# Windowed attention: one score product by key with maxima from transposed 32x32 blocks, in place of a second score product by query

### Which function is being tuned?

```python
x = x + _L0_attn_ref(_layernorm(x), Wq, Wk, Wv, Wo)
x = x + _L0_ffn_ref(_layernorm(x), w_router, w1, w2, bias)

def _L0_attn_ref(x, Wq, Wk, Wv, Wo):        # H = 16, D_H = 8, W = 64
    q = split_heads(x @ Wq)
    k = split_heads(x @ Wk)
    v = split_heads(x @ Wv)
    idx = jnp.arange(Lx)[:, None] + (jnp.arange(W) - (W - 1))[None, :]
    invalid = idx < 0
    idx = jnp.clip(idx, 0, Lx - 1)
    scores = jnp.einsum('bhld,bhlwd->bhlw', q, jnp.take(k, idx, axis=2)) * scale
    scores = jnp.where(invalid, -jnp.inf, scores)
    attn = jax.nn.softmax(scores, axis=-1)
    ctx = jnp.einsum('bhlw,bhlwd->bhld', attn, jnp.take(v, idx, axis=2))
    return ctx.transpose(0, 2, 1, 3).reshape(Bx, Lx, D_OUT) @ Wo
```

### What does the change do?

The scores are made once, by key (`fill`: mask, then 4 products), and left in the banks. VectorE takes maxima over the 32 keys of each block with a reduction whose input is transposed in 32x32 blocks (`part_max`); four products with the identity bring the four partial maxima of each query to the free axis (`maxima_T`); VectorE reduces those four, negates, splits the result into a bfloat16 high and low part, and spreads them into a block-diagonal bfloat16 operand (`shifts`). Two products with `ones` add that operand to the scores in the banks (`shifted`), and the exponential follows as before. `sT_ps` has two sets of two banks, one for each unit of a tile; `s_ps` and `picks` are gone. The order of the slots on TensorE, VectorE and ScalarE changes with it; some routing work moves among VectorE's fills.

```diff
         ident = sb("ident", [P, P])
         headmask = sb("headmask", [P, H])
         quadmask = sb("quadmask", [P, HQ])
-        onehot = sb("onehot", [P, 2, BLK], BF16)
+        onehot = sb("onehot", [P, BLK], BF16)
         window = sb("window", [P, 3, P], BF16)
-        picks = sb("picks", [P, 16 + 8, P], BF16)
-        moving = sb("moving", [P, 2, BLK], BF16)
+        groups = sb("groups", [P, 16], BF16)
+        lowrow = sb("lowrow", [P, 1])
         before = sb("before", [P, P], BF16)
         ones = sb("ones", [P, P], BF16)
...
         v_sb = sb("v_sb", [P, PAIRS, 4, HP, STRIP])
         qbd = [sb(f"qbd{i}", [P, 2, HQ, BLK]) for i in range(4)]
-        negmax = sb("negmax", [P, 2, 16])
-        negmax_hi = sb("negmax_hi", [P, 16], BF16)
+        kmax = sb("kmax", [P, 2, 2 * 16])
+        negmax = sb("negmax", [P, 32])
+        negmax_hi = sb("negmax_hi", [P, 32], BF16)
+        negmax_hl = sb("negmax_hl", [P, 32], BF16)
+        moving = sb("moving", [P, 2, 16, 32], BF16)
         probsT = sb("probsT", [P, 2, 2, 2, HQ, BLK])
         u_sb = sb("u_sb", [P, 4, P])
...
         y_sb = sb("y_sb", [P, 2, 4, D])
         hT = sb("hT", [P, 2, FC, 4 * P])
-        s_ps = ps("s_ps", [P, 2, 512])
-        sT_ps = ps("sT_ps", [P, 2, 512])
+        sT_ps = ps("sT_ps", [P, 2, 2, 512])
         u_ps = ps("u_ps", [P, 512])
         o_ps = ps("o_ps", [P, 512])
...
                 p = t // 2
                 pool.wait_ge(s_q_sb, n + 1)
                 if not early:
-                    pool.wait_ge(s_scoresT, 2 * g - 6)
+                    pool.wait_ge(s_fill, 2 * g - 6)
                 q = qT[:, p % 2, (t % 2) * P:(t % 2 + 1) * P].rearrange("p (b q) -> p b q", b=2)
                 heads = quadmask[:, :].unsqueeze(1).unsqueeze(3)
...
             def exps(g, gp):
                 act.wait_ge(s_scoresT, 2 * g + gp + 1)
                 nc.scalar.activation(probsT[:, gp].rearrange("p b k h q -> p (b k h q)"),
-                                     sT_ps[:, :, :].rearrange("p b c -> p (b c)"), ACT.Exp).then_inc(s_exp, 1)
+                                     sT_ps[:, gp].rearrange("p b c -> p (b c)"), ACT.Exp).then_inc(s_exp, 1)
             def weighted_out(g):
...
                 return nc.vector.tensor_copy(ln1[:, bass.ds(seq % 2, 1), 1, :].rearrange("p o t -> p (o t)"),
                                              rs_y[:, lo:lo + TILES])
-            def score_max(g, gp):
-                dve.wait_ge(s_scores, 2 * g + gp + 1)
-                nc.vector.tensor_reduce(negmax[:, 0, gp * 8:gp * 8 + 8],
-                                        s_ps[:, :, :].rearrange("p b (c j) -> p (b c) j", c=4),
-                                        AX.X, ALU.max, negate=True).then_inc(s_max, 1)
-            def low_part(g):
-                dve.wait_ge(s_max, 2 * g + 2)
-                nc.vector.tensor_copy(negmax_hi[:, :], negmax[:, 0, :]).then_inc(d_hi, 1)
-                dve.wait_ge(d_hi, g + 1)
-                nc.vector.tensor_tensor(out=negmax[:, 1, :], in0=negmax[:, 0, :], in1=negmax_hi[:, :],
-                                        op=ALU.subtract).then_inc(s_low, 1)
-            def maxima_out(g):
-                dve.wait_ge(s_maxT, g + 1)
-                nc.vector.tensor_copy(moving[0:STRIP, :, :].rearrange("p h q -> p (h q)"),
-                                      s_ps[0:STRIP, 0, 0:P]).then_inc(s_moving, 1)
+            def part_max(u):
+                dve.wait_ge(s_fill, u + 1)
+                nc.vector.tensor_reduce(kmax[:, u % 2, :], sT_ps[:, u % 2].rearrange("p b (c q) -> p (b c) q", q=32),
+                                        AX.X, ALU.max, apply_transpose=True).then_inc(s_kmax, 1)
+            def shifts(u):
+                dve.wait_ge(s_maxT, u + 1)
+                nc.vector.tensor_reduce(negmax[:, :], tail_ps[:, MAXIMA:MAXIMA + P].rearrange("p (k q) -> p q k", q=32),
+                                        AX.X, ALU.max, negate=True).then_inc(s_negmax, 1)
+                dve.wait_ge(s_negmax, u + 1)
+                nc.vector.tensor_copy(negmax_hi[:, :], negmax[:, :]).then_inc(d_hi, 1)
+                dve.wait_ge(d_hi, u + 1)
+                nc.vector.scalar_tensor_tensor(out=negmax_hl[:, :], in0=negmax_hi[:, :], scalar=lowrow[:, 0:1],
+                                               in1=negmax[:, :], op0=ALU.mult, op1=ALU.add).then_inc(d_hl, 1)
+                dve.wait_ge(d_hl, u + 1)
+                nc.vector.tensor_tensor(out=moving[:, u % 2, :, :],
+                                        in0=negmax_hl[:, :].unsqueeze(1).to_broadcast([P, 16, 32]),
+                                        in1=groups[:, :].unsqueeze(2).to_broadcast([P, 16, 32]),
+                                        op=ALU.mult).then_inc(s_moving, 1)
             def normalise(g):
                 dve.wait_ge(s_uT, g + 1)
@@ -791,18 +791,14 @@
             dve.wait_ge(c_pool, 7)
             nc.vector.tensor_reduce(quadmask[:, :], headmask[:, :].rearrange("p (g h) -> p h g", g=QUADS),
                                     AX.X, ALU.add)
-            for pair in (onehot, moving):
-                last = nc.vector.tensor_tensor(out=pair[:, :, :], in0=ident[:, 0:BLK].unsqueeze(1).to_broadcast([P, 2, BLK]),
-                                               in1=ident[:, BLK:P].unsqueeze(1).to_broadcast([P, 2, BLK]), op=ALU.add)
-            last.then_inc(c_dve, 1)
-            highs = ident[0:STRIP, 0:16]
-            lows = ident[0:STRIP, 16:32]
-            nc.vector.tensor_tensor(out=picks[0:STRIP, 0:16, :], in0=highs.unsqueeze(2).to_broadcast([STRIP, 16, P]),
-                                    in1=lows.unsqueeze(2).to_broadcast([STRIP, 16, P]), op=ALU.add)
-            for i in range(4):
-                nc.vector.tensor_tensor(out=picks[0:STRIP, 16 + 2 * i:18 + 2 * i, :],
-                                        in0=highs[:, 4 * i:4 * i + 2].unsqueeze(2).to_broadcast([STRIP, 2, P]),
-                                        in1=lows[:, 4 * i:4 * i + 2].unsqueeze(2).to_broadcast([STRIP, 2, P]), op=ALU.add)
+            nc.vector.tensor_tensor(out=onehot[:, :], in0=ident[:, 0:BLK], in1=ident[:, BLK:P],
+                                    op=ALU.add).then_inc(c_dve, 1)
+            for b in range(2):
+                half = slice(b * HALF, (b + 1) * HALF)
+                nc.vector.tensor_reduce(groups[half, :], ident[half, half].rearrange("p (s h c) -> p h c s", s=2, h=2)[:, b, :, :],
+                                        AX.X, ALU.max)
+            nc.vector.tensor_reduce(lowrow[:, :], ident[:, :].rearrange("p (b h c) -> p h b c", b=2, h=2)[:, 1, :, :], AX.XY,
+                                    ALU.add, negate=True)
             nc.vector.memset(ones[:, :], 1.0)
...
             def slot(b, t, chain, route, first=False, last=False):
                 g = b * TILES + t
                 ahead = t + 1 < TILES or not last
-                if ahead:
-                    score_max(g + 1, 0)
-                fill(b, t, 0, chain, route, first, last)
-                if ahead:
-                    score_max(g + 1, 1)
-                    low_part(g + 1)
+                part_max(2 * g + 1)
+                if not first and t == 7:
+                    for part in ("ranks", "first", "mark"):
+                        pick(route, 1, part)
+                    gates(route, b - 1, 0)
                 if not (first and t < 2):
                     residual(g - 2)
                 if not first and t == 6:
                     logits(b)
                 if not first and t == 7:
                     positions(route, b - 1, 0)
+                shifts(2 * g + 1)
+                fill(b, t, 0, chain, route, first, last)
+                if ahead:
+                    part_max(2 * g + 2)
                 if not (first and t == 0):
                     normalise(g - 1)
                 if ahead:
-                    maxima_out(g + 1)
+                    shifts(2 * g + 2)
                 fill(b, t, 1, chain, route, first, last)
...
                     last = mm(proj_ps[:, w * P:(w + 1) * P], xnT[:, at:at + P], wv_sb[:, :], start=True, stop=True)
                 last.then_inc(s_v, 1)
-            def scores(t, gp):
-                masks = window[:, 0:2, :] if t == 0 else window[:, 1:3, :]
+            def fill(t, gp):
                 for b in range(2):
                     half = slice(b * HALF, (b + 1) * HALF)
-                    mm(s_ps[:, b, :].rearrange("p (k h j) -> p k h j", k=2, h=2),
-                       onehot[half, :, :].rearrange("p h q -> p (h q)"),
-                       masks[half].unsqueeze(2).to_broadcast([HALF, 2, 2, P]), start=True, stop=True)
-                for blk in range(2):
-                    at = (2 * t + blk) * BLK
-                    for p2 in range(2):
-                        for b in range(2):
-                            rows = slice(STRIP * (2 * gp + b), STRIP * (2 * gp + b + 1))
-                            c = 2 * blk + p2
-                            last = mm(s_ps[:, b, c * P:(c + 1) * P],
```

(159 more changed lines are left out.)

### What did one profiled run look like?

How to read it: one execution, slowest core, us unless ns; L and a number is a source line. 1 busy time by engine, 2 the same in 40 slices (tenths; PEclk the granted TensorE clock), 3 DMA queues, 4 the chain that set the end, 5 groups by cost and what they waited for, 6 DMA issues and landing times.

```text
span 1044.6 us, 22534 instructions
## 1 busy us (share of the span) xinstructions
PE 913.4 (87%) x9352; PEld 716.9 (69%) x9352; DVE 445.9 (43%) x1243; ACT 348.5 (33%) x576; POOL 486.8 (47%) x466
## 2 busy tenths in 40 slices
PE   2599999999999999999999999995059979799790
PEld 1467777777777777777777777773049968688690
DVE  5235445455466466466555554655011212112110
ACT  1223333333333333433333333331024424333330
POOL 4201122146236425506425514605618777787777
PEclk9999999999999999999999999996569989989895
DMA  2920010011011010001001001101124545455433
GB/s 77 379 104 7 7 52 6 7 47 34 9 39 34 17 36 30 23 28 39 17 12 55 24 6 50 33 6 62 45 92 54 96 75 96 54 95 96 74 34 33
DMA packets 48589, 54.42 MB, mean 52 GB/s; under 512 B 6001, under 2 KB 37384, under 8 KB 47472
## 3 DMA queue, kind: packets, MB, share of 16 engines
q0 software_dynamic: 22528, 17.22, 11.5%
q1 hardware_dynamic: 25968, 35.86, 10.4%
HBM read 17.70 MB, written 31.59 MB: 47 GB/s over the span
## 4 chain that ended last, share of the span: by engine, by line
PE 62%; POOL 15%; issue 13%; DMA 5%; DVE 4%; SPq 1%; POOLq 0%; ACT 0%; DVEq 0%; ACTq 0%
PE s_ps L1026 14%; PE sT_ps L1050 13%; POOL out L466 12%; PE u_ps L1059 7%; PE sT_ps L1043 6%; PE s_ps L1017 4%; PE tail_ps L1081 3%; PE o_ps L1068 3%; PE proj_ps L1009 3%; DMA out<-y_sb,xg 2%; PE tail_ps L1074 2%; DMA x_sb<-in_L_attn_x 2%; POOL slots_dram L372 2%; PE tail_ps L1095 1%; PE proj_ps L1002 1%
## 5 line engine op out<-in xcount | busy, mean ns | idle before, releaser
L647 DVE TENSOR_REDUCE negmax<-s_ps 128x8 f32<-128x1024 f32 x128 | 156.7, 1224 | 245.9 <-PE s_ps L1026 231.2
L466 POOL DMA_INDIRECT out<-y_sb,xg x128 | 198.3, 1549 | 81.0 <-DVE y_sb L962 41.5
L504 ACT ACTIVATE probsT<-sT_ps 128x1024 f32<-128x1024 f32 x128 | 131.0, 1024 | 301.9 <-PE sT_ps L1050 301.9
L382 POOL TENSOR_TENSOR xbias<-x_sb,bias_sb 128x256 f32<-128x256 f32 x32 | 23.2, 724 | 316.6 <-DVE x_sb L678 316.6
L1026 PE MATMUL s_ps<-kT,qbd 32*128 32x128 f32 x2048 | 154.0, 290 | 0.0
L1026 PEld LDWEIGHTS s_ps<-kT,qbd 32*128 32x128 f32 x2048 | 129.0, 192 | 30.2 <-issue 30.2
L1050 PE MATMUL sT_ps<-qbd,kT 32*128 32x256 f32 x1024 | 148.7, 408 | 0.0
L372 POOL DMA_INDIRECT slots_dram<-send_rows,slot_id x112 | 109.4, 977 | 73.5 <-issue 37.4
L1050 PEld LDWEIGHTS sT_ps<-qbd,kT 32*128 32x128 f32 x1024 | 89.3, 188 | 20.4 <-issue 0.8
L366 POOL TENSOR_TENSOR qbd<-qT,quadmask 128x512 f32<-128x512 f32 x64 | 66.6, 1047 | 48.3 <-ACT qT L492 45.3
L1059 PE MATMUL u_ps<-probsT,v_sb 128*32 128x128 f32 x2048 | 83.8, 282 | 0.2 <-ACT probsT L504 0.2
(11 more groups left out here) (137 smaller groups left out, 1188.6 us busy)
## 6 DMA issues: line engine op xcount, KB each, us to landing
slots_dram<-empty_rows SPq DMA_DIRECT2D x8, 1096.0 KB, 14.0
xg<-slots_dram SPq DMA_DIRECT2D x32, 274.0 KB, 4.1
out<-xbias SPq DMA_DIRECT2D x32, 128.0 KB
w_sb<-in_L_ffn_w SPq DMA_DIRECT2D x16, 256.0 KB, 3.2
send_rows<-rows_sb SPq DMA_DIRECT2D x7, 548.0 KB, 3.0
out<-y_sb,xg POOLq DMA_INDIRECT x128, 3.3
slots_dram<-send_rows,slot_id POOLq DMA_INDIRECT x112
out<-empty_rows SPq DMA_DIRECT2D x1, 1024.0 KB, 21.6
```

Source lines behind the costliest of these rows:

```text
L466: pool.indirect_dma_start(out=out, out_offset=bass.IndirectOffsetOnAxis(ap=xg[:, r, 4 * c + k, ROW - 1:ROW].bitcast(U32), axis=0), in_=y_s ...
L504: nc.scalar.activation(probsT[:, gp].rearrange("p b k h q -> p (b k h q)"), sT_ps[:, :, :].rearrange("p b c -> p (b c)"), ACT.Exp).then_in ...
L647: nc.vector.tensor_reduce(negmax[:, 0, gp * 8:gp * 8 + 8], s_ps[:, :, :].rearrange("p b (c j) -> p (b c) j", c=4), AX.X, ALU.max, negate=T ...
```

### How fast was the old version?

| what | value |
|---|---|
| time, median of 3 runs | 1043.8 us (1043.79 to 1049.07) |
| time of the profiled execution | 1046.44 us |
| its span, first to last instruction | 1044.6 us |
| mean granted TensorE clock, share of full speed | 0.952 |
| PE (TensorE matmul) busy | 913.4 us, 87% of the span |
| DVE (VectorE) busy | 445.9 us, 43% |
| POOL (GpSimd) busy | 486.8 us, 47% |
| ACT (ScalarE) busy | 348.5 us, 33% |
| the chain of work that ended last, by engine | PE 62%, POOL 15%, issue 13%, DMA 5%, DVE 4% |

### What did the forecast say?

TensorE was taken to bound the attention; with waits on VectorE a tile would take about 8.3 us instead of 9.8, 1.5 us x 64 = 96 us less. That gave 945 us, between 895 and 1005 with 8 chances in 10.

### What happened to the run time?

Change in run time: +8.8%.

The changed kernel takes 1146.8 us (median of 10 runs, 1130.8 to 1173.4) against 1045.7 us (10 runs, 1043.8 to 1049.5), where 945 us had been forecast. Some executions of a kernel get a lower clock and are slower than its other ones, so every ratio here is of the fast executions alone: 1.088, 95% interval 1.083 to 1.093, which is some 92 us more. The profiled execution has a span of 1147.5 us and a mean granted TensorE clock of 0.814; before it was 1044.6 us and 0.952.

A forecast was written before the change was run, and what follows sets the result against it.

The forecast's parts named there:

- TensorE will wait on VectorE, and a tile will take about 8.3 us instead of 9.8: Attention: VectorE stands between `fill` and `shifted`, so TensorE waits; about 8.3 us a tile, 96 us less over 64 tiles.
- a slow transposed reduction: VectorE in attention: transposed reduction at half speed, about 10.3 us a tile, time about 1075 us; slower given 0.12.
- The transposed reduction stays at about 1.22 us: VectorE's big reduction in attention: stays at about 1.22 us if the transposed reading costs nothing more.
- VectorE needs some 7.6 us a tile, with waits about 8: VectorE per attention tile: 5.6 us now, some 7.6 us with the new steps, about 8 with waits between dependent steps.
- Net 2.5 us of 9.8, so TensorE alone would allow 7.3 us a tile: TensorE per attention tile: 3.8 us removed, 1.3 us added, net 2.5 us of 9.8, so 7.3 us for TensorE alone.
- The expert stage is unchanged: Expert stage, outside the attention: claimed unchanged by the edit.

### Why was the prediction wrong?

**Main cause.** TensorE's granted clock in the attention fell from 0.99 to 0.78, some 350 of 793 us at 1.2 GHz, because VectorE's new chain between the scores and their shift makes TensorE pause, by up to 3 us at a time. Counted in clock cycles the attention became 65 us shorter (691 x 0.99 = 684 against 793 x 0.78 = 619 us at full clock); the lower clock cost 167 us, so it came out 102 us longer. The proof that pauses this short do it is the kernel before with 15 pauses of 1.92 us put in, 29 us in all: it took 1198 us instead of 1045 (1173 in its fastest execution), for nearly the same clock cycles in the attention (686 against 684 us at full clock). And the changed kernel with VectorE's four steps left out, TensorE's products unchanged, took 973 us at a clock of 0.90 in the attention. The Trainium skill says in "TensorE: Matmul & The Clock Gate", section "HAM oscillation — how this bites in real kernels", that a TensorE which waits between bursts of products falls to the half clock, so that each next burst starts slow. The traces agree: behind a pause of 2.95 us the same group of score products took 2.07 us instead of 1.13. The waits of the kernel told of there are of 3 to 5 us; here 1.92 us was enough.

**TensorE will wait on VectorE, and a tile will take about 8.3 us instead of 9.8.** This is the step that failed. The waiting was forecast, and was priced as time alone, at full clock; that the waits could lower the clock, 1.00 where the forecast was read, was put at nothing without a reason. The range left no room for it, and the one way to a slower kernel that was named was a slow transposed reduction. The measured attention takes 793/64 = 12.4 us a tile, against 691/64 = 10.8 before; at full clock its cycles would be 619/64 = 9.7 against 684/64 = 10.7. So 65 of the 96 us forecast came in cycles, and the clock, which had no term in the sum, took 167 away.

**The transposed reduction stays at about 1.22 us.** Right: 1.238 us. The way to a slower kernel that was forecast did not happen; it came out slower by another way.

**VectorE needs some 7.6 us a tile, with waits about 8.** Its busy time was 547.6/64 = 8.6 us a tile. The sum was right for steps that nothing disturbs: three of the four steps stretch while GpSimd works, by some 63 us in all and by up to 2.5 us at once, and without those 63 us it is 7.6. These single long ones make the longest pauses for the shift operand. With the cast and the fused step taken out, the kernel took 1049 us, 0.998 of the time before instead of 1.088; with two reductions of the same plain length in their place, which don't stretch, it took 1069 us, 1.026 of it. So some 65 of the 94 us between 0.998 and 1.088 come from the stretching. The profile before had a hint of it, in its own 16-element cast from 390 to 478 us, with a mean of 374 ns where the subtraction behind it had 219:

```profile
L653 DVE CAST negmax_hi<-negmax 128x16 bf16<-128x16 f32 x8 | 3.0, 374 | 0.3
```

**Net 2.5 us of 9.8, so TensorE alone would allow 7.3 us a tile.** Right in direction, too large. With VectorE's four steps taken out and TensorE's products unchanged, two tiles at full clock took 16.71 us, 8.36 each, so the net is about 1.5 us. Some 0.4 us of the miss is that the sum took durations, which overlap, for the time until the next group starts (1.16 against 1.09 us, 0.61 against 0.54), and that the four transposing products took 0.36 us instead of 0.28. The rest lies in a wait of about 0.4 us in the two tiles and in groups that hold TensorE a little longer beside their new neighbours (the transposes of `u_sb` 0.58 us instead of 0.49). At 8.36 us a tile and full clock the change would have gained some 1.5 x 64 = 96 us (estimate). That this is what was forecast for the whole is luck: the forecast's 8.3 us was meant for waits on VectorE.

**The expert stage is unchanged.** Right: the rest of the span is 354 us before and after.

**What stays open.** Of the 68 us that TensorE waited in the changed kernel from 130 to 700 us, 33 were for the shift operand and the rest for other results of VectorE; how much of the lost clock each of them brought was not taken apart. With all four steps out the clock still fell behind six of seven pauses of only 0.56 us. So there is something beside the length of a pause, perhaps the router's small products just ahead of it; this was not tried. Filling the changed kernel's pauses with products of zeros brought the clock from 0.78 to 0.89 and the ratio to the time before from 1.088 to 1.064, in spite of 62 us more work; that it did not bring more was put down to the pauses left, and not tested further.

### What carries over to other kernels?

Here a TensorE that hardly ever waited held 2.4 GHz, and one that waited for up to 3 us at a time lost it for 44% of the attention. Before TensorE's work is cut so far that it waits on another engine, price each pause not at its length but at the tens of microseconds at half clock that can follow, here 128 to 154 us for 29 us of pauses. When a chain of small VectorE steps comes to stand between two products, look at what GpSimd does at the time, and choose forms that didn't stretch beside it in the trace (reductions; here a reduction that writes bfloat16 at once, without the low part of the maxima, won back some 94 us by leaving out the cast and the step behind it).

### What did the hardware show that was not expected?

- A single pause of 1.92 us, among tiles that had no other gap, was followed by nearly 30 us at 1.2 GHz while TensorE was busy for all of them (10.00 of 10.00 us at a clock of 0.50, twice in a row); behind three of the 15 pauses in the same run the clock did not fall at all.
- A VectorE cast of 128x32 elements took between 0.181 and 2.681 us; the 36 that took over 0.25 us all lay beside GpSimd's operations, and in another run a reduction of about the same length stayed between 0.185 and 0.188 us.
- A reduction of 128x1024 elements that transposes in 32x32 blocks took 1.238 us, against 1.224 us for the plain one of the same size.
